# Second attention with fewer waits of TensorE, and local layers whose passes overlap

## The chip, the cores and the metric

The kernel runs on one core of one Trainium2 chip. A core has five engines that work through instruction queues of their own: TensorE (matmuls and turns, that is transposes by an identity matrix; PE in the profile, its weight loads PEld), VectorE (DVE), ScalarE (ACT), GpSimd (POOL) and SyncE (SP, which here only issues DMA transfers). They wait for each other by semaphores. The metric is the time of one execution on the device in microseconds, the median of several runs.

## The reference, cut to what matters

`x` has 4 batches of 1024 tokens with 256 features, all in float32. Four blocks follow one another:

```python
x = x + attention0(context, layernorm(x))       # the context has 154 positions
x = x + experts(layernorm(x))                   # 8 experts, 2 of them for a token
x = x + attention1(layernorm(x), context)       # 16 heads of 12, over 154 positions
x = x + local(layernorm(x))                     # 2 layers; no normalization of x between them

def layer(x):                                   # a layer of local
    q, k, v = split(shift(x) @ wqkv)            # 8 heads of 64; shift: half of the features come
    q, k = rotate(l2norm(q)), rotate(l2norm(k)) # from the token before
    x = x + softmax_in_windows(q, k) @ v @ wo   # a window of 128 and the one before it
    h = layernorm(shift(x)) @ w1 + b1           # w1: 256 x 1364, an a and a gate half of 682
    return x + (a(h) * gelu(gate(h))) @ w2 + b2
```

In the last line of the first part, the `x` that goes into `local` is normalized, and the `x` that it is added to is the one before normalization: it has to be kept, or read again.

## The kernel before, in words

Five stages follow one another, each with a block of its own for every engine: the first attention, the routing of tokens, the experts, then the two that the change touches, `attention1` (line 1335 on) and `local_layers` (line 1795 on). Within a block, the program of each engine is written out by hand: what stands in its queue stands there in the order of the source, and a semaphore is all that moves one engine after another.

**Second attention.** 32 tiles of 128 tokens, each in 4 groups of 4 heads, so 128 groups. GpSimd gathers for each tile the experts' outputs (`gather`, one indirect DMA for each tile, into one of R = 8 buffers), adds them to x (`sums`, line 1503), adds the bias of the projection on the way (line 1507), and takes the inverse deviations. In the prologue it issues all eight gathers, and then does sums and deviations of four tiles. VectorE normalizes a tile, TensorE turns it (`turn_xn`, 1556), projects the queries (1563) and takes the scores of a group (1585). ScalarE exponentiates; TensorE turns the exponentials (`turn`, 1594: two halves of a group, three turns each), VectorE copies them out of PSUM, TensorE multiplies them with the values (`times_v`, 1623) and, a tile later, projects (`project`, 1570). The reciprocals of the sums are spread by GpSimd for two groups at once (`spread`, 1520) and turned by TensorE into the same bank as the exponentials of a group's first half (`turn_r`, 1604). Of that bank VectorE must only read when both are in it:

```python
if k == 0 and g and g % 2 == 0:
    turn_r(g // 2 - 1).then_inc(r_turned, 1)
    pe.wait_ge(r_turned, g // 2)
    pe.sem_inc(turned, 1)
else:
    ins.then_inc(turned, 1)
```

TensorE so waits, in every second group, for its own turn before it says that the bank is ready.

**Local stage.** A loop over 4 passes, one for each batch, with the two layers written out in its body (GpSimd and SyncE loop over the layers as well). A layer has 8 tiles of 128 tokens. Its attention goes tile by tile: queries and keys (`query_key`, 2071), squares and their sums, the power -1/2 on GpSimd (2014), rotation, scores (2105), exponentials (ScalarE, 2326), turns (2121), times values, output projection (2149). Then the feed-forward part in NG = 2 groups of 4 tiles and HC = 6 chunks of the 682 hidden features: for each chunk the gate and a matmuls (2188), Gelu, and a product; after the last chunk of a group the down matmuls (2198, `down`), which VectorE adds to x (`x2_out`, 2556).

Between the layers of a pass the next layer's turns of x, its first queries and keys, and VectorE's `first_tile` already stand within the last feed-forward group. Between two passes they do not. At the end of a pass VectorE waits for all of x, adds the x that was loaded into XR (2626), and SyncE stores all of it (1988, 1 MB) after the loads of the next weights (`load_b`, 1961 on). TensorE and VectorE jump back to the head of their loops (2047). Only there does VectorE wait for the inverse deviations and normalize all eight tiles (2446), TensorE turns them in pairs (2044), ScalarE copies them out of PSUM, and queries, keys and `first_tile` of tile 0 follow. Before the first pass, one transfer brings x, and VectorE waits for it, for the masks and the rotation tables before it reaches the loop.

Of the kernel before, what the change touches and what calls it, by code (L numbers as in the profile page):

```python
# [11 lines left out]
P = 128  # L12
# [1322 lines left out]
def attention1(nc, c, w, scratch):  # L1335
# [10 lines left out]
    with ExitStack() as es:  # L1346
# [20 lines left out]
        fence = sb("fence", [P, 1])  # L1367
        K1 = sb("K1", [P, 2, DC, NCTX])
# [26 lines left out]
        consts = sem("consts")  # L1395
        halves = sem("halves")
# [25 lines left out]
        r_turned = sem("r_turned")  # L1422
# [15 lines left out]
        with nc.Block() as block:  # L1438
            @block.sync
            def _(sp):  # L1440
# [23 lines left out]
                load_x(0)  # L1464
                load_x(1)
                load_keys(0)
                sp.dma_start(cols[:], w["cols1"]).then_inc(consts, 16)
                sp.dma_start(wq[:], w["wq1"]).then_inc(consts, 16)
                sp.dma_start(bo[:], w["bo1"].partition_broadcast(P)).then_inc(consts, 16)
                sp.dma_start(wo[:], w["wo1"]).then_inc(consts, 16)  # L1470
                sp.wait_ge(cleared, 2)
                load_values(0)
                for t in range(2, R):
                    load_x(t)
# [15 lines left out]
            def _(gp):  # L1490
# [5 lines left out]
                def sums(t):  # L1496
# [6 lines left out]
                    gp.tensor_tensor(X2[:, s, :], XA[:, s, :], G[:, s, :], ALU.add).then_inc(x2_ready, 1)  # L1503
                    if t == 0:
                        gp.wait_ge(consts, 64)
# [10 lines left out]
                def spread(k):  # L1516
                    gp.wait_ge(rden_ready, k + 1)
                    if k > 1:
                        gp.wait_ge(r_turned, k - 1)
# [5 lines left out]
                for t in range(R):  # L1525
                    gather(t)
                gp.wait_ge(halves, 2)
                for t in range(4):
                    sums(t)
                    inverse_deviation(t)  # L1530
                for g in range(U):
# [4 lines left out]
                    if u == 0 and n + 4 < NT:  # L1536
                        sums(n + 4)
                    if u == 2 and n + 4 < NT:
# [11 lines left out]
            def _(pe):  # L1550
# [15 lines left out]
                def project(t):  # L1566
                    pe.wait_ge(ot_ready, DC * (t + 1))
                    pe.wait_ge(qt_ready, min(t + 3, NT))
# [20 lines left out]
                def turn(g, k):  # L1589
# [37 lines left out]
                pe.wait_ge(consts, 64)  # L1627
                turn_xn(0)
                queries(0)
                scores(0)  # L1630
                for g in range(U + 4):
# [5 lines left out]
                    if g == U:  # L1637
                        pe.wait_ge(em_kept, 2 * U - 1)
                        turn_r(CHUNKS - 1).then_inc(r_turned, 1)
# [12 lines left out]
            def _(a):  # L1652
# [25 lines left out]

                a.wait_ge(ns_ready, 3)
                keep_xn(0)  # L1680
# [15 lines left out]
            def _(v):  # L1696
# [41 lines left out]
                def keep_r():  # L1738
                    v.wait_ge(r_turned, CHUNKS)
# [999 lines left out]
```

## Time and profile before

| | |
|---|---|
| median of 3 runs | 3304.92 us (3302.53 to 3306.62) |
| profiled execution | 3305.09 us, span in the trace 3303.3 us |
| busy TensorE (matmuls) | 3040.3 us, 92% of the span |
| busy TensorE (weight loads) | 1976.4 us, 60% |
| busy VectorE | 1814.2 us, 55% |
| busy ScalarE | 1537.6 us, 47% |
| busy GpSimd | 640.2 us, 19% |
| mean granted clock of TensorE | 0.966 of full speed |
| load of x into the local stage | 1024 KB, median 7.7 us to landing |
| second set of weights of a local layer | transfers of 1368 and 684 KB (`in_w`) |

A share of the span is a mean over five stages. The second attention runs from about 1170 to 1594 us, the local stage from there to the end, its four passes some 425 us each. So a busy share of 92% leaves 263 us without a matmul over all stages; where they lie is read from the single stages and from the places that the change touches.

### The profile page before, as it was taken

How to read it: one execution, taken by the hardware profiler on the slowest of the kernel's cores; microseconds unless marked ns; L12 is line 12 of the kernel's file. 1: busy time of each engine (PE TensorE's matmuls, PEld its weight loads, DVE VectorE, ACT ScalarE, POOL GpSimd, SP SyncE). 2: the span in 40 equal slices, each digit the busy share in tenths (PEclk: the TensorE clock that was granted, in tenths of full speed). 3: DMA queues.
4: the chain of work that ended last, by engine and by line, in shares of the span. 5: the costliest groups of instructions: out<-in, count | busy, mean ns of one | idle time of the engine just before them, and what ended most of it. 6: DMA issues, size and time to landing. Idle time of an engine off the chain costs nothing.

```text
span 3303.3 us, 54306 instructions
## 1 busy us (share of the span) xinstructions
PE 3040.3 (92%) x18544; PEld 1976.4 (60%) x18545; DVE 1814.2 (55%) x4863; ACT 1537.6 (47%) x4141; POOL 640.2 (19%) x768
## 2 busy tenths in 40 slices
PE   8979999988999979999599998999989999899998
PEld 4557777765666646666365654655646556556564
DVE  5556666652222257777574654756537456375563
ACT  5546666641111135555364552644626446264461
POOL 5511211120000033331130210302103022031220
PEclk9989999998999989999799999999999999999999
DMA  4382322311000021110300002000020000200001
GB/s 130 121 262 58 96 91 61 119 40 29 24 23 22 13 58 35 34 39 15 114 1 28 28 28 67 1 28 28 20 74 1 28 28 1 84 11 28 28 1 67
DMA packets 120902, 162.10 MB, mean 49 GB/s; under 512 B 22707, under 2 KB 108955, under 8 KB 116157
## 3 DMA queue, kind: packets, MB, share of 16 engines
q1 hardware_dynamic: 115836, 140.20, 13.7%
q0 software_dynamic: 4800, 18.49, 1.6%
q8 instruction: 150, 2.46, 0.3%
q14 instruction: 116, 0.94, 0.1%
HBM read 103.95 MB, written 54.71 MB: 48 GB/s over the span
## 4 chain that ended last, share of the span: by engine, by line
PE 24%; DVE 15%; issue 10%; ACT 2%; DMA 1%; DVEq 0%; SPq 0%
PE s_QK L2188 5%; PE s_T L2198 5%; PE s_SC L2188 5%; DVE s_SBE L2501 4%; DVE s_ss L2466 2%; DVE s_RQ L2484 2%; PE s_QK L2071 2%; DVE s_M L2471 2%; DVE s_M L2475 2%; PE s_T L2149 1%; PE s_OB L2166 1%; PE s_SC L2105 1%; PE s_OB L2136 1%; PE s_VB L2083 1%; PE s_VB L2044 1%
## 5 line engine op out<-in xcount | busy, mean ns | idle before, releaser
L2501 DVE CUSTOM_DVE_ANT_0 s_SBE<-s_SC,s_mask,s_rn 128x256 f32<-128x256 f32 x512 | 216.5, 476 | 255.5 <-issue 241.8
L2326 ACT ACTIVATE s_SBE<-s_SBE,s_nm 128x256 f32<-128x256 f32 x512 | 255.2, 504 | 51.9 <-DVE s_nm L2501 51.7
L1676 ACT ACTIVATE s_E<-s_SC,s_mn 128x154 f32<-128x154 f32 x512 | 194.0, 391 | 163.7 <-DVE s_mn L1722 163.7
L2071 PE MATMUL s_QK<-s_wqkv,s_XTA 128*128 128x512 f32 x512 | 257.8, 631 | 7.9 <-ACT s_XTA L2291 7.1
L1246 PE MATMUL s_A<-gate_up,s_XT 128*128 x560 | 254.5, 597 | 2.8 <-ACT s_XT L1299 2.8
L2014 POOL TENSOR_TENSOR s_rn<-s_ssm,s_mhalf 128x16 f32<-128x16 f32 x64 | 185.5, 2899 | 366.9 <-DVE s_ssm L2467 366.9
L2021 POOL TENSOR_TENSOR s_RD<-s_rden,s_ones 128x256 f32<-128x256 f32 x128 | 116.8, 913 | 568.4 <-DVE s_rden L2508 568.4
L943 ACT ACTIVATE s_E<-s_E,s_pm 128x1178 f32<-128x1178 f32 x128 | 162.4, 1270 | 45.9 <-DVE s_pm L1069 45.9
L1305 ACT ACTIVATE s_SG<-s_A 128x512 f32<-128x512 f32 x70 | 41.8, 597 | 296.2 <-PE s_A L1246 296.1
L838 PE MATMUL s_T<-ident,s_E 128*128 128x128 f32 (+1 forms) x1280 | 178.3, 278 | 1.4 <-ACT s_E L943 1.1
L2121 PE MATMUL s_T<-ident,s_SBE 128*128 128x128 f32 x1024 | 143.0, 286 | 36.8 <-ACT s_SBE L2326 36.8
L838 PEld LDWEIGHTS s_T<-ident,s_E 128*128 128x128 f32 (+1 forms) x1280 | 135.8, 137 | 61.2 <-ACT s_E L943 49.5
L1246 PEld LDWEIGHTS s_A<-gate_up,s_XT 128*128 128x128 f32 x560 | 106.0, 192 | 108.8 <-issue 106.0
L1316 DVE COPY s_HT<-s_T 128x512 f32<-128x512 f32 x70 | 48.3, 691 | 222.9 <-PE s_T L1261 222.9
L2198 PE MATMUL s_T<-s_w,s_SBE 114*128 114x256 f32 x768 | 169.7, 379 | 0.0
L2198 PEld LDWEIGHTS s_T<-s_w,s_SBE 114*128 114x128 f32 x768 | 145.2, 190 | 26.5 <-issue 7.8
L2340 ACT COPY s_RB<-s_OB 128x256 f32<-128x256 f32 x128 | 47.7, 372 | 242.3 <-PE s_OB L2140 242.3
L933 ACT COPY s_ET<-s_T 128x512 f32<-128x512 f32 x256 | 137.5, 589 | 46.5 <-PE s_T L838 46.5
L2105 PE MATMUL s_SC<-s_KT,s_QT 64*128 64x256 f32 x1024 | 145.2, 402 | 11.8 <-ACT s_KT L2321 11.8
L1736 DVE COPY s_EM<-s_T 128x384 f32<-128x384 f32 (+1 forms) x256 | 145.6, 570 | 18.2 <-PE s_T L1594 18.1
L2334 ACT COPY s_ET<-s_T 128x512 f32<-128x512 f32 x256 | 138.9, 588 | 21.7 <-PE s_T L2121 14.4
L2071 PEld LDWEIGHTS s_QK<-s_wqkv,s_XTA 128*128 128x128 f32 x512 | 94.9, 204 | 89.5 <-issue 78.5
(319 smaller groups left out, 6554.9 us busy)
## 6 DMA issues: line engine op xcount, KB each, us to landing
scratch_regions<-s_zero SPq DMA_DIRECT2D x32, 516.0 KB, 5.7
s_wqkv<-in_wqkv SPq DMA_DIRECT2D x9, 1536.0 KB, 6.5
s_w<-in_w SPq DMA_DIRECT2D x9, 1368.0 KB
s_X<-in_x SPq DMA_DIRECT2D x64, 128.0 KB, 2.6
gate_up<-in_gate_up SPq DMA_DIRECT2D x8, 1024.0 KB, 19.2
scratch_x<-s_X SPq DMA_DIRECT2D x64, 128.0 KB, 2.1
s_w<-in_w SPq DMA_DIRECT2D x9, 684.0 KB
s_XS<-scratch_x SPq DMA_DIRECT2D x5, 1024.0 KB, 7.7
```

What stands on the lines that cost most here:

```text
L838: ins = pe.transpose(T[n % 2][0:rows, at * P:(at + 1) * P], E[:, j % 2, r, k * P:k * P + rows], ident[:])
L943: a.activation(E[:, j % 2, r, :], E[:, j % 2, r, :], ACT.Exp, scale=-1.0, bias=pm[:, j % 2, r, 2:3], accum_out=den[:, j % 2, r:r + 1]).the ...
L1246: ins = pe.matmul(A[u % 2][:, n, :], XT[:, s % 2, k, :], GU[:, bass.ds(groups[s], 1), (e * DC + k) * 2 + n, :].rearrange("p a n -> p (a n) ...
L1676: a.activation(E[:, g % 2, k, i * NCTX:(i + 1) * NCTX], SC[g % 2][:, k, i * NCTX:(i + 1) * NCTX], ACT.Exp, scale=-1.0, bias=mn[:, g % 2, 2 ...
L1736: v.tensor_copy(EM[:, g % 2, k, 0:width], T[k][:, 0:width]).then_inc(em_kept, 1)
L2014: gp.tensor_tensor(rn[:, n % 2, :, :].rearrange("p h a -> p (h a)"), ssm[:], mhalf[:], ALU.pow).then_inc(rn_ready.sem, 1)
L2071: ins = pe.matmul(QK[:, m * 512:(m + 1) * 512], XTA[:, k, n * P:(n + 1) * P], wqkv[:, k, m * INNER:(m + 1) * INNER], start=(k == 0), stop= ...
L2105: ins = pe.matmul(SC[:, r * 512 + h // 2 * 2 * P:r * 512 + (h // 2 + 1) * 2 * P], QT[rows, pair, :], KT[rows, pair, n:n + 2, :].rearrange( ...
L2188: ins = pe.matmul(a[0:HCW, m * 512:m * 512 + GW], w1[:, k, (1 - m) * HC + ch, :], HN[q % 2][:, k, :], start=(k == 0), stop=(k == DC - 1))
L2198: ins = pe.matmul(T[s // 2][:, s % 2 * D:(s % 2 + 1) * D], UT[:, ch, s * P:(s + 1) * P], w2[:, ch, :], start=(ch == 0), stop=(ch == HC - 1))
L2326: ins = a.activation(E[:, g % 2, h, :], SM[:, g % 2, h, :], ACT.Exp, scale=-1.0, bias=nm[:, g, h:h + 1], accum_out=den[:, g, h:h + 1])
L2501: ins = v.tensor_tensor_reduce(SM[:, g % 2, h, :], SC[:, h % 2 * 512 + h // 2 * 2 * P:h % 2 * 512 + (h // 2 + 1) * 2 * P], mask[:, min(n, ...
```

## The change

In `attention1`:
- `turn_r`'s semaphore is gone. The turn of the reciprocals itself counts up `turned`, without a wait on TensorE; `spread` and `keep_r` wait for counts of `turned` instead.
- On GpSimd the prologue issues two gathers, then for each of four tiles the sum, the inverse deviation and one more gather, then the last two gathers, then the bias of four tiles, which was within `sums` (`with_bias`).
- SyncE loads in another order, and the constants are waited for apart (columns, query weights, the rest). VectorE normalizes tile 0 before the columns are there. ScalarE does an exponential of one column first.

In `local_layers`:
- Before the loop: x of the first pass comes in four loads of two tiles, with what tile 0 needs between them; each pair is normalized, turned and copied by itself, and tile 0 goes to the end of its rotation ahead of the masks and of the other tiles' tables.
- For later passes: x is normalized in place in XS in the last feed-forward group of the pass before, pair by pair, turned there (`turn_xs`) and copied; queries, keys and `first_tile` of the next pass stand before the down matmuls of that group, as they do between layers. The statistics of the next x move to the first group of layer 1. In the last pass all of this is done as well, on an x that is loaded again and not used.
- The x that is added at the end is added in that first group too, and the last `x2_out` writes the sum of all straight to XR. The result is stored in four pieces; the next weights are loaded between the second and the third.
- GpSimd and SyncE loop over passes, with two layers written out. ScalarE does an exponential of one column at the start of a layer.

```diff
@@ attention1, GpSimd
-                for t in range(R):
-                    gather(t)
+                gather(0)
+                gather(1)
                 gp.wait_ge(halves, 2)
                 for t in range(4):
                     sums(t)
                     inverse_deviation(t)
+                    gather(t + 2)
+                for t in range(6, R):
+                    gather(t)
+                for t in range(4):
+                    with_bias(t)
@@ attention1, TensorE
                     if k == 0 and g and g % 2 == 0:
-                        turn_r(g // 2 - 1).then_inc(r_turned, 1)
-                        pe.wait_ge(r_turned, g // 2)
-                        pe.sem_inc(turned, 1)
-                    else:
-                        ins.then_inc(turned, 1)
+                        ins = turn_r(g // 2 - 1)
+                    ins.then_inc(turned, 1)
@@ local_layers, SyncE
-                    sp.wait_ge(final.sem, final.now(b, 0))
-                    sp.dma_start(out[bass.ds(b * SEQ, SEQ), :].rearrange("(n p) d -> p n d", p=P), XR[:]).then_inc(stored.sem, 16)
...
+                        for j in range(N // 2):
+                            if j == N // 4:
+                                sp.wait_ge(w2_done.sem, w2_done.now(i, N - 1))
+                                load_b((l + 1) % DEPTH)
+                            if l + 1 == DEPTH:
+                                sp.wait_ge(x2_ready.sem, x2_ready.now(i, j))
+                                sp.dma_start(out[bass.ds(b * SEQ + 2 * j * P, 2 * P), :].rearrange("(n p) d -> p n d", p=P),
+                                             XR[:, 2 * j:2 * j + 2, :]).then_inc(stored.sem, 16)
@@ local_layers, TensorE
+                def turn_xs(b, j):
+                    pe.wait_ge(xa_ready.sem, xa_ready.now(b, j))
+                    if j:
+                        pe.wait_ge(xa_kept.sem, xa_kept.now(b, j - 1))
+                    turn_pair(XS, 2 * j, xa_turned)
...
                         values(0)
+                        if l == 0:
+                            pe.wait_ge(x2_ready.sem, x2_ready.prev(i, N // 2 - 1))
                         turn_qk(0)
...
+                                if 0 < ch < 5 and q + 1 == NG and l + 1 == DEPTH:
+                                    turn_xs(b + 1, ch - 1)
-                            if q == NG - 1 and l + 1 < DEPTH:
+                            if q == NG - 1:
                                 at(u_ready, NG * HC - 2)
...
                                 query_key(0, 0)
@@ local_layers, VectorE
+                def norm_pair(j):
+                    for n in (2 * j, 2 * j + 1):
+                        ins = v.tensor_scalar(XS[:, n, :], XS[:, n, :], mv[:, n, 0:1], rs[:, 1, n:n + 1], ALU.subtract, ALU.mult)
+                    ins.then_inc(xa_ready.sem, 1)
...
                                     at(x1_turned, N - 1)
+                                    if l + 1 == DEPTH:
+                                        v.wait_ge(xr_loaded.sem, xr_loaded.now(b, 0))
+                                        for k in range(NG):
+                                            step(v.tensor_tensor(X[:, k * S:(k + 1) * S, :], X[:, k * S:(k + 1) * S, :], XR[:, k * S:(k + 1) * S, :], ALU.add))
...
+                                if l + 1 == DEPTH and q == 0 and ch == 3:
                                     v.wait_ge(xs_loaded.sem, xs_loaded.now(b + 1, 0))
-                                    x_stats(i + 1)
+                                    x_stats(b + 1)
+                                if l + 1 == DEPTH and q == NG - 1 and ch < 2:
+                                    v.wait_ge(rs_ready.sem, rs_ready.now(b + 1, 0))
+                                    norm_pair(2 * ch)
+                                    norm_pair(2 * ch + 1)
...
-                            ahead = q == NG - 1 and l + 1 < DEPTH
+                            ahead = q == NG - 1
                             for p in range(2):
-                                if ahead:
+                                if ahead and (p == 0 or l == 0):
                                     at_pass[0] = i + 1
                                     first_tile() if p == 0 else scale_k(0)
...
-                    v.wait_ge(x2_ready.sem, x2_ready.now(b * DEPTH + DEPTH - 1, N // 2 - 1))
-                    v.wait_ge(xa_turned.sem, xa_turned.now(b, 11))
-                    v.wait_ge(xr_loaded.sem, xr_loaded.now(b, 0))
-                    v.tensor_tensor(XR[:], X[:], XR[:], ALU.add).then_inc(final.sem, 1)
```

GpSimd at the start of the second attention, before (IX holds the indices, XA the loaded x, X the sum of both, RD the spread reciprocals):

```order
L1494 DMA s_G<-scratch_ys,s_IX 128x256 x8
L1503 TENSOR_TENSOR s_X<-s_XA,s_G 128x256
L1507 TENSOR_TENSOR s_XB<-s_X,s_bo 128x256
L1512 TENSOR_TENSOR s_rs<-s_mv,s_eps 128x1
L1514 TENSOR_TENSOR s_rs<-s_rs,s_mhalf 128x1
```

The same place in the changed program; after these rows come two more tiles in the same way, and then the second piece:

```order
L1498 DMA s_G<-scratch_ys,s_IX 128x256 x2
L1507 TENSOR_TENSOR s_X<-s_XA,s_G 128x256
L1519 TENSOR_TENSOR s_rs<-s_mv,s_eps 128x1
L1521 TENSOR_TENSOR s_rs<-s_rs,s_mhalf 128x1
L1498 DMA s_G<-scratch_ys,s_IX 128x256
L1507 TENSOR_TENSOR s_X<-s_XA,s_G 128x256
```

```order
L1498 DMA s_G<-scratch_ys,s_IX 128x256 x3
L1514 TENSOR_TENSOR s_XB<-s_X,s_bo 128x256 x4
L1507 TENSOR_TENSOR s_X<-s_XA,s_G 128x256
L1514 TENSOR_TENSOR s_XB<-s_X,s_bo 128x256
L1527 COPY s_RD<-s_rden 128x128
```

The first sum stands behind two gathers, where it stood behind eight. The first copy into RD stands behind the same gathers, sums and deviations as before.

TensorE at the end of a pass, before (T holds the down matmuls' sums, VB the bank for turns and values):

```order
L2198 MATMUL s_T<-s_w,s_SBE 128x256 x13
L2064 REGISTER_ALU
L2205 REGISTER_ALU
L2044 MATMUL s_VB<-ident,s_X 128x128 x4
L2198 MATMUL s_T<-s_w,s_SBE 128x256 x6
L2064 REGISTER_ALU
L2205 REGISTER_ALU
L2044 MATMUL s_VB<-ident,s_X 128x128 x4
L2047 REGISTER_ALU
L2047 COMPARE_AND_BRANCH
```

The same place in the changed program, from the last gate and a matmuls on:

```order
L2244 MATMUL s_SC<-s_RQ,s_w 114x512 x4
L2120 REGISTER_ALU
L2120 ISA
L2127 MATMUL s_QK<-s_wqkv,s_XTA 128x512 x4
L2120 ISA
L2254 MATMUL s_T<-s_w,s_SBE 128x256 x5
L2120 REGISTER_ALU
L2254 MATMUL s_T<-s_w,s_SBE 128x256 x7
L2120 REGISTER_ALU
L2254 MATMUL s_T<-s_w,s_SBE 128x256 x12
L2114 REGISTER_ALU
L2114 COMPARE_AND_BRANCH
```

The next pass's first queries and keys now stand ahead of the 24 down matmuls, the turns are gone from between these, and the jump stands right behind the last of them.

## Rows read from the trace of the kernel before

**Rows 1.** Windows: stretch, length, busy PE, PEld, DVE, ACT, POOL, clock, DMA, GB/s.
```profile
1200.00:1590.00 390.00, 370.60 (x3243) 258.20 (x3239) 286.49 (x643) 227.99 (x1091) 110.19 (x204) 1.00 0.10 29
1594.00:1620.00 26.00, 0.00 (x0) 0.00 (x0) 7.97 (x28) 1.28 (x1) 2.04 (x5) 0.55 0.74 255
1620.00:1637.00 17.00, 13.46 (x40) 6.79 (x40) 7.61 (x14) 5.18 (x12) 2.90 (x1) 0.80 0.61 145
2038.00:2050.00 12.00, 8.62 (x24) 4.74 (x24) 2.46 (x8) 3.24 (x8) 0.00 (x0) 0.62 0.54 178
3256.00:3278.00 22.00, 22.00 (x60) 9.81 (x59) 9.78 (x24) 5.42 (x10) 1.83 (x2) 1.00 0.01 1
```

**Rows 2.** Waits of TensorE, 1200 to 1590: total us, times, longest.
```profile
PE s_T L1594 <- PE s_T L1604: 10.4, 33, 0.4
PE s_Y L1556 <- PE s_T L1604: 8.9, 29, 0.3
```

**Rows 3.** Timeline of TensorE, one tile: start, us, instruction, idle before and releaser.
```profile
1565.62 1.03 PE L1570 MATMUL s_Y<-s_wo,s_OT 128*128 128x256 f32 x4
...
1574.81 0.55 PE L1594 MATMUL s_T<-ident,s_E 128*128 128x128 f32 x3
1575.19 0.27 PE L1604 MATMUL s_T<-ident,s_RD 128*128 128x128 f32 x1
1575.77 0.52 PE L1594 MATMUL s_T<-ident,s_E 128*128 128x128 f32 x3 [0.30 <-PE s_T L1604]
...
1578.12 1.03 PE L1570 MATMUL s_Y<-s_wo,s_OT 128*128 128x256 f32 x4
```

**Rows 4.** Timeline of GpSimd and TensorE at the second attention's start.
```profile
1172.27 1.02 POOL L1494 DMA_INDIRECT s_G<-scratch_ys,s_IX  x1 [0.65 <-DVE s_IX L1752]
...
1182.61 0.73 POOL L1503 TENSOR_TENSOR s_X<-s_XA,s_G 128x256 f32<-128x256 f32 x1
...
1198.11 0.29 POOL L1520 COPY s_RD<-s_rden 128x128 f32<-128x128 f32 x1 [0.49 <-DVE s_rden L1729]
...
1200.61 0.27 PE L1604 MATMUL s_T<-ident,s_RD 128*128 128x128 f32 x1
```

**Rows 5.** Timeline at the local stage's start; below, a group of the page.
```profile
1602.95 2.71 DVE L2425 BATCH_NORM_STATS2 s_st<-s_XS 128x6 f32<-128x256 f32 x8 [3.10 <-DMA s_XS<-scratch_x]
...
1620.18 1.11 PE L2044 MATMUL s_VB<-ident,s_X 128*128 128x128 f32 x4 [26.55 <-DVE s_X L2446]
...
1637.44 1.16 PE L2105 MATMUL s_SC<-s_KT,s_QT 64*128 64x256 f32 x8
...
L2014 POOL TENSOR_TENSOR s_rn<-s_ssm,s_mhalf 128x16 f32<-128x16 f32 x64 | 185.5, 2899 | 366.9 <-DVE s_ssm L2467 366.9
```

**Rows 6.** Timeline of TensorE between two layers and between two passes.
```profile
1817.22 3.60 PE L2071 MATMUL s_QK<-s_wqkv,s_XTA 128*128 128x512 f32 x8
...
1838.38 1.13 PE L2105 MATMUL s_SC<-s_KT,s_QT 64*128 64x256 f32 x8
...
2018.35 7.93 PE L2198 MATMUL s_T<-s_w,s_SBE 114*128 114x256 f32 x36
...
2057.87 1.13 PE L2105 MATMUL s_SC<-s_KT,s_QT 64*128 64x256 f32 x8
```

**Rows 7.** TensorE's loop branch (ns: least, median, most); VectorE around its own.
```profile
L2047 PEldq COMPARE_BRANCH  x4: 83/6494/6789, 2030.3 to 3289.8; - x4
...
2030.96 2.29 DVE L2626 TENSOR_TENSOR s_XR<-s_X,s_XR 128x2048 f32<-128x2048 f32 x1 [0.92 <-PE s_VB L2044]
2037.57 2.67 DVE L2446 TENSOR_SCALAR s_X<-s_XS,s_mv,s_rs 128x256 f32<-128x256 f32 x8 [4.31 <-issue]
```

**Rows 8.** Timeline of ScalarE in the second layer.
```profile
1842.51 1.28 ACT L2326 ACT_TABLE_LOAD   x1
```

**Rows 9.** Timeline of SyncE's queue at the end.
```profile
3288.99 0.33 SPq L1961 DMA_DIRECT2D s_w<-in_w  x1
...
3292.79 0.41 SPq L1988 DMA_DIRECT2D y<-s_XR  x1
```

More of the change, by code:

```diff
@@ L1765, in _ @@
                     key_blocks(v, 0, *part)
-                for t in range(2):
-                    tile_stats(t)
-                    tile_norm(t)
+                tile_stats(1)
+                tile_norm(1)
                 lowest(0)
@@ L1939, in local_layers @@
         x2_ready = sig("x2_ready", N // 2)
-        final = sig("final", 1)
-        stored = sig("stored", 1, 16)
+        stored = sig("stored", N // 2, 16)
         NCONST = 2
-        dve = Steps(sem("dve_steps"), DEPTH * (N + 1 + 3 * NG))
+        dve = Steps(sem("dve_steps"), DEPTH * (N + 1 + 3 * NG) + 2 * NG - NG)
         statted = sem("statted")
         first_turns = sem("first_turns")
+        first_x = [sem(f"first_x{j}") for j in range(4)]
+        first_w = sem("first_w")
+        first_gains = sem("first_gains")
+        first_statted = sem("first_statted")
+        first_stats = sem("first_stats")
+        first_sums = sem("first_sums")
+        first_rstd = sem("first_rstd")
+        first_step = sem("first_step")
+        warmed = sb("warmed", [P, 1])
         mask_turned = sem("mask_turned")
@@ L2007, in inverse_deviations, with layer @@
                     gp.tensor_tensor(rs[:, 1, :], rs[:, 0, :], mhalf[:, 0:N], ALU.pow).then_inc(rs_ready.sem, 1)
-                inverse_deviations(0)
-                with gp.Fori(0, BATCH * DEPTH) as i:
+                for j in range(4):
+                    pair = slice(2 * j, 2 * j + 2)
+                    gp.wait_ge(first_stats, j + 1)
+                    gp.tensor_tensor(rs[:, 0, pair], mv[:, pair, 1], eps[:, 0:2], ALU.add).then_inc(first_sums, 1)
+                    gp.wait_ge(first_sums, j + 1)
+                    gp.tensor_tensor(rs[:, 1, pair], rs[:, 0, pair], mhalf[:, 0:2], ALU.pow).then_inc(first_rstd, 1)
+                gp.sem_inc(pool_sum, 1)
+                gp.sem_inc(rs_ready.sem, 1)
+                def layer(i, then):
                     def inverse_norms(n):
@@ L2030, in _ @@
                             inverse_norms(n + 2)
-                    inverse_deviations(i + 1)
+                    if then is not None:
+                        inverse_deviations(then)
+                with gp.Fori(0, BATCH) as b:
+                    layer(b * DEPTH, None)
+                    layer(b * DEPTH + 1, b + 1)
             @block.tensor
             def _(pe):
-                for q in (xa_turned, qk_done, v_done, q_turned, k_turned, scored, ep_turned, eo_turned, av_done,
+                for q in (xa_turned, x2_turned, qk_done, v_done, q_turned, k_turned, scored, ep_turned, eo_turned, av_done,
                           y_done, x1_turned, mean_done, var_done, g_done, a_done, w2_done):
@@ new lines, in scaled_k @@
+                def scaled_k(n):
+                    v.tensor_tensor(heads(RQ[:, 1, :]), heads(RQ[:, 1, :]), rn[:, n % 2, HL:, :].to_broadcast([P, HL, HDL]),
+                                    ALU.mult).then_inc(k_ready.sem, 1)
+                first_pair(0)
+                v.sem_inc(statted, 1)
+                v.sem_inc(stats.sem, 1)
+                v.wait_ge(first_gains, 32)
+                v.tensor_tensor(RT[:, 0, :, :], turns[:, 0, :, :], gains[:], ALU.mult).then_inc(first_turns, 1)
@@ new lines, in _, with first @@
+                first_pair(1)
+                v.wait_ge(sq_done.sem, sq_done.now(0, 0))
+                def first(ins):
+                    ins.then_inc(first_step, 1)
+                    v.wait_ge(first_step, 1)
+                squares_of(first)
+                v.wait_ge(first_turns, 1)
+                rotate(0)
+                v.wait_ge(qk_read.sem, qk_read.now(0, 0))
+                v.tensor_tensor(RQ[:], M1[:], M2[:], ALU.add).then_inc(q_ready.sem, 1)
+                first_pair(2)
```

228 lines of the change are left out of this document (128 added, 100 removed).

## Prediction, made before the changed kernel ran

> **What bounds the kernel now.** I read the windows first, then the waits of TensorE, then the timeline at the places that the diff touches. In the second attention TensorE is busy for 370.60 of 390 us at a granted clock of 1.00, while VectorE has 286.49 and ScalarE 227.99 [rows 1]. The 19.4 us that are missing are all there in the waits: 33 waits of a turn and 29 of a normalized tile's turn, 10.4 and 8.9 us, each for the turn that stands just ahead on the same engine [rows 2]. Nothing else makes TensorE wait. The reader is to see that a tile takes 12.50 us from one projection to the next [rows 3], and that this is the sum of what TensorE issues. So this stage is bound by TensorE's own order, and a wait taken out of it is time won, until another engine is late.
>
> The local stage is different. TensorE stands still for 26.55 us before its first turn [rows 5], and the clock is granted at 0.55 while it does [rows 1]. Between two layers of a pass the way from the last gate matmul to the first scores of the next layer is 1838.38 - 1817.22 = 21.16 us, with the 3.60 us of the next layer's first queries and keys at its start. Between two passes the same way, from the first down matmul to the scores, is 2057.87 - 2018.35 = 39.52 us [rows 6]. There the last layer ends, x is added, the loop jumps back, x is normalized, turned and projected, and only then do scores start; and in the stretch after the jump the clock is granted at 0.62 [rows 1]: the lower of 1.2 and 2.4 GHz for three quarters of it.
>
> **The change part by part.** The sum is made against the profiled execution's 3305.09 us (span 3303.3 and 1.8 around it); the median of the runs shown is 3304.92, so the two are one.
>
> 1. Attention, no wait for its own turn. From the turn of the reciprocals to the next turn it is 1575.77 - 1575.19 = 0.58 us; from the first turn of E to that of the reciprocals, three turns on, 0.38, so 0.13 each [rows 3]. Without the wait the next turn can follow after 0.12, and 0.46 go, 62 times [rows 2]: 28.5 us. The idle time alone, 19.3, is the lower bound of a full gain; the pipelining of the turn that is counted as busy makes up the rest. Below that only if another engine is late: per 12.50 us tile VectorE has 286.49/390 x 12.50 = 9.2 us of work, ScalarE 7.3 [rows 1], and a tile would take 11.6. Both fit. I take 28.5; ends 14 (half of it, if VectorE's order is late) and 29.
>
> 2. Attention's start. The first sum ran at 1182.61, behind eight gathers that began at 1172.27, 1.29 us each [rows 4]. Now it stands behind two, at about 1172.3 + 2.6 + a landing, near 1175.5: 7 us earlier. But eight gathers, five sums, five bias adds and four inverse deviations all still stand ahead of the first spread of the reciprocals on GpSimd, which ran at 1198.11 after only 0.49 us of waiting [rows 4]. They now wait in between: for a landing and for the statistics of three tiles, each a way to VectorE and back. I put the spread at 1198.5 to 1199.5. TensorE's turn of the reciprocals, at 1200.61 before [rows 4], waits for it. So of 7 us I count 1.5; ends 7 and -1.
>
> 3. First pass of the local stage. Before, one load brings all of x (first statistics at 1602.95, after a wait of 3.10), and masks, rotation tables and all eight tiles come before the first turn at 1620.18; the first scores are at 1637.44 [rows 5]. Now x comes in pairs, and tile 0 goes ahead to its rotation while the others follow. What ends last then is VectorE's queue: it has 7.97 + 7.61 = 15.6 us of work from 1594 to 1637 [rows 1], none of which goes. Starting near 1600.6 (a quarter of the load takes three quarters of the 3.10 away at most), and waiting four times for GpSimd (I put 1 us to each) and some 4 us for the first queries and keys at the lower clock (3.60 for such a piece at the full one [rows 6]), it is through near 1624. GpSimd's 2.9 us power for tile 0 (L2014 in [rows 5]) stands behind the last pair and is ready then too. Values, turns and one more query half, about 6 us, put the scores at 1630: 7.5 us less; ends 4 and 11.
>
> 4. The three ways between passes. What stays is the way between two layers, 21.16; two pairs of x are turned ahead of the downs in place of behind them, which is a microsecond at most (four turns take 1.11 [rows 5]). Added is the jump. TensorE's compare-and-branch of the loop takes 6.49 us at the median, and VectorE stands 4.31 us for "issue" after its last add [rows 7]. Both now lie on the path, since values and scores stand right behind them; part of TensorE's runs under downs that are still queued, and VectorE's under TensorE's. With 2 us of it seen, and 1 for the clock that falls in the gap, the way is 24.2 us: 39.5 - 24.2 = 15.3 won, three times 46. Ends: a way of 21 (the jump hidden), 18.5 won each, and one of 33 (6.5 behind 4.3, and the clock), 6.5 won each.
>
> The page "Advanced Engine Details and Errata" of the Trainium skill (Control Flow Timing) gives a compare-and-branch as about 108 ns. The row shows 6.49 us for this one [rows 7], so the measured value stands; by the page's figure the way would be near 20.5 us and this part near 57. The same page (ISA Cache) says that an engine holds only a few blocks of instructions, 128 KB on TensorE, which would fit a loop body that must be fetched anew; no row shows the fetch itself, and nothing here is worked out from it.
>
> 5. ScalarE's exponential table. Between layers it is loaded in 1.28 us ahead of the first exponentials [rows 8]; now it is loaded at the layer's start, under the values' matmuls. TensorE waits for these exponentials, VectorE's chain for the next tile does not, so half: 4 x 0.64 = 2.5; ends 0 and 5.
>
> 6. The end. Before, x is added (2.29 us [rows 7]), then 1 MB is stored behind the 2 MB of weights that nobody needs; a load issues at 3288.99 and the store at 3292.79 [rows 9], and the end is at 3303.3, so the store takes 10.5 us to its end. Now the last pass also projects a first tile of a pass that does not exist (3.60 us ahead of the downs [rows 6]). The loads then start near 3292.8, and the last two quarters of the output stand behind them on SyncE's queue. Half a megabyte less behind them makes up 2 to 2.5 of the 10.5. Cost 1; ends 0 and 3.
>
> Moved work that I cost at nothing: the pass's own x added back (2.29 us [rows 7]) and the next pass's statistics (2.71 us [rows 5]) lie on VectorE in the first feed-forward group, the norms of the pairs (2.67 us [rows 7]) in the second. Their cover is TensorE's gate and down matmuls: in the second group of the last pass it is busy for 22.00 of 22 us, VectorE for 9.78 [rows 1], so 12 us are free there. Were the cover gone, each would show in full, 7.7 us a pass, 23 over the three ways.
>
> Sum: 28.5 + 1.5 + 7.5 + 46 + 2.5 - 1 = 85. 3305.1 - 85 = 3220.
>
> **The rivals.**
> - VectorE takes over in the attention. For it: its work per tile is 80% of the new period, in a fixed order with TensorE. Against it: in the rows it is TensorE that is waited for. Half of part 1 goes: 3234.
> - Both jumps are seen in full, one behind the other. For it: TensorE needs VectorE's scaled keys, which now stand behind VectorE's own jump. Against it: VectorE's jump can begin before TensorE's ends. Won is 6.5 in place of 15.3, three times: 26 less, 3246.
> - The jump is quick, because it starts before the weight loads, and TensorE finds its code there: 3 x 3.2 more, and a little of part 3's and 5's upper ends: 3209. Against it: of the loop's four branches only the shortest takes 83 ns, and the median 6.49 us [rows 7]. The page of the Trainium skill named above would come out here too.
> - Slower: the clock. If after each jump TensorE stayed at 1.2 GHz through the first tiles, each stretch of work would take twice its time; from 28 us of full-speed work per boundary on, 3 x 28 eats the 85, and twice that gives 3390. Today the stretches of 12 and 17 us right after longer idle times already have a mean of 0.62 and 0.80 [rows 1], so that the clock is back within them; this speaks against it.
> - The start of the attention is no rival of its own: that its first part gives nothing is within part 2.
>
> **How the numbers follow.** The forecast has 0.70 (own range 3204 to 3238), VectorE 0.09, the jumps in full 0.10, the quick jump 0.08, the clock 0.03. So faster by over 0.2% (what a measurement of this kernel can tell, 6.6 us) has 0.96, within it 0.01, slower 0.03. The range takes in the quick jump and the jumps in full, each with a margin for the bounds of parts 2, 3 and 5: 3198 to 3254.
>
> **What would show it.** Part 1: no wait for L1604's turn in the waits, and a projection every 11.6 us; if it is 12 or more, VectorE or ScalarE is named as releaser. Part 2: the first sum near 1175.5, and a long wait of TensorE for GpSimd's spread near 1199. Part 3: first scores some 36 us after the stage's first load rather than 40. Part 4: from the last gate matmul to the scores 22 to 27 us, and the branch's length. Part 6: the last store behind the weights. If TensorE shows long waits for VectorE inside the feed-forward groups, the work that I cost at nothing is what I had wrong.

## The result, and the profile after

The changed kernel took 3222.56 us (median of 4 runs, 3221.51 to 3225.6) against 3305.36 us for the kernel before. The ratio is 0.9752, with a 95% interval of 0.9735 to 0.9769. 3220 had been forecast. The profiled execution has a span of 3219.4 us in place of 3303.3, so 83.9 us less. Where they went is read at the places of the rows ahead of the prediction.

**Second attention.** Windows of the changed kernel, with the columns of [rows 1]: the attention and, read further down, the start of the local stage. Below them stands the same view of two ways between passes, for TensorE alone (busy, clock, DMA share, GB/s):

```profile
1196.00:1558.00 362.00, 360.16 (x3261) 260.54 (x3261) 282.45 (x650) 227.96 (x1090) 112.63 (x210) 1.00 0.11 31
1569.00:1598.00 29.00, 16.05 (x42) 8.32 (x42) 13.63 (x29) 6.76 (x14) 5.54 (x7) 0.65 0.71 237
...
1999.50:2004.00 4.50, 4.50 (x10) 0.50 0.81 229
2400.70:2408.30 7.60, 4.63 (x19) 1.00 0.83 267
```

TensorE is busy for 360.16 of 362 us, where 19 of 390 us were missing [rows 1]; VectorE, at 282.45, is still behind it. The waits of [rows 2] are gone; of TensorE's waits from 1195 to 1580 these are left, all of them at the two ends of the stretch:

```profile
PE s_VB L2096 <- DVE s_XS L2498: 9.7, 1, 9.7
PE s_T L1616 <- POOL s_RD L1527: 2.4, 1, 2.4
PE s_QK L2110 <- DMA s_wqkv<-in_wqkv: 1.8, 1, 1.8
PE s_Y L1585 <- DVE s_OT L1763: 0.5, 1, 0.5
```

The timeline of TensorE, for two projections in mid-stage and one turn of the reciprocals (L1616):

```profile
1510.40 1.03 PE L1585 MATMUL s_Y<-s_wo,s_OT 128*128 128x256 f32 x4
1521.92 1.03 PE L1585 MATMUL s_Y<-s_wo,s_OT 128*128 128x256 f32 x4
...
1552.92 0.27 PE L1616 MATMUL s_T<-ident,s_RD 128*128 128x128 f32 x1
1553.03 0.49 PE L1609 MATMUL s_T<-ident,s_E 128*128 128x128 f32 x3
```

A tile takes 11.52 us where it took 12.50, and the next turn follows the reciprocals' after 0.11 us, not 0.58 [rows 3].

**Its start.** GpSimd's gathers, first sum and first spread, and TensorE's turn of it:

```profile
1171.30 1.01 POOL L1498 DMA_INDIRECT s_G<-scratch_ys,s_IX  x1 [0.67 <-DVE s_IX L1765]
...
1175.14 0.72 POOL L1507 TENSOR_TENSOR s_X<-s_XA,s_G 128x256 f32<-128x256 f32 x1 [1.55 <-DMA s_G<-scratch_ys,s_IX]
...
1197.44 0.28 POOL L1527 COPY s_RD<-s_rden 128x128 f32<-128x128 f32 x1
...
1197.78 0.33 PE L1616 MATMUL s_T<-ident,s_RD 128*128 128x128 f32 x1 [2.40 <-POOL s_RD L1527]
```

From the first gather the first sum now stands at 3.84 us (10.34 before), but the turn at 26.48 (28.34 before) [rows 4].

**The local stage.** TensorE's timeline from the last projection of the attention to the first scores, and then over the first way between passes, with VectorE's last sum and first scaled keys:

```profile
1558.46 1.13 PE L1585 MATMUL s_Y<-s_wo,s_OT 128*128 128x256 f32 x4 [0.46 <-DVE s_OT L1763]
1569.34 1.09 PE L2096 MATMUL s_VB<-ident,s_XS 128*128 128x128 f32 x4 [9.74 <-DVE s_XS L2498]
...
1586.39 1.12 PE L2096 MATMUL s_VB<-ident,s_XS 128*128 128x128 f32 x4 [8.48 <-DVE s_XS L2498]
...
1597.92 1.13 PE L2161 MATMUL s_SC<-s_KT,s_QT 64*128 64x256 f32 x8
...
1980.29 3.60 PE L2127 MATMUL s_QK<-s_wqkv,s_XTA 128*128 128x512 f32 x8
1983.72 10.53 PE L2254 MATMUL s_T<-s_w,s_SBE 114*128 114x256 f32 x48
1994.29 0.69 DVE L2651 TENSOR_TENSOR s_XR<-s_T,s_X 128x512 f32<-128x512 f32 x1 [3.70 <-PE s_T L2254]
...
1998.75 0.69 DVE L2532 TENSOR_TENSOR s_RQ<-s_RQ,s_rn 128x512 f32<-128x512 f32 x1 [3.77 <-issue]
1999.49 1.12 PE L2148 MATMUL s_T<-ident,s_RQ 128*128 128x128 f32 x4 [3.07 <-DVE s_RQ L2532]
...
2003.95 1.88 PE L2161 MATMUL s_SC<-s_KT,s_QT 64*128 64x256 f32 x8
```

From the last projection to the first scores it is 39.46 us; before it was 44.95 (the projection then began at 1592.49). The ways between passes are 23.66 us here and 21.49 and 21.39 at the next two, against 39.52 [rows 6]. VectorE at the stage's start, from its first statistics of x to tile 0's keys:

```profile
1566.26 0.75 DVE L2504 BATCH_NORM_STATS2 s_st<-s_XS 128x6 f32<-128x256 f32 x2 [0.52 <-DMA s_XS<-scratch_x]
...
1572.55 0.43 DVE L2539 TENSOR_TENSOR s_RT<-s_turns,s_gains 128x256 f32<-128x256 f32 x1 [3.36 <-DMA s_turns<-in_turns]
1573.28 0.75 DVE L2504 BATCH_NORM_STATS2 s_st<-s_XS 128x6 f32<-128x256 f32 x2 [0.30 <-DMA s_XS<-scratch_x]
...
1578.57 1.22 DVE L2517 TENSOR_REDUCE s_ss<-s_SQ 128x16 f32<-128x1024 f32 x1 [2.43 <-ACT s_SQ L2360]
...
1591.80 0.69 DVE L2532 TENSOR_TENSOR s_RQ<-s_RQ,s_rn 128x512 f32<-128x512 f32 x1 [0.31 <-DVE s_RT L2557]
```

TensorE's jump and, below it, VectorE's, in the columns of [rows 7], and SyncE's queue at the end, to set beside [rows 9]:

```profile
L2114 PEldq COMPARE_BRANCH  x4: 83/3374/3499, 1990.3 to 3202.6; - x4
L2559 DVEq COMPARE_BRANCH  x4: 60/68/73, 1994.4 to 3206.6; - x4
```

```profile
3206.53 0.36 SPq L1985 DMA_DIRECT2D s_w<-in_w  x1
...
3208.89 1.23 SPq L2026 DMA_DIRECT2D y<-s_XR  x2
```

TensorE's jump begins at 1990.3, while its down matmuls are still queued to 1994.2, and takes 3.4 us; it is over before they are. What the reader is to see in the way is VectorE: its last sum ends at 1994.98, its next instruction starts 3.77 us later, and TensorE waits 3.07 us for it. VectorE's branch itself is on record with 0.06 to 0.07 us; the stand comes behind it and has no instruction of its own ("issue": nothing that the profile shows was waited for).

Between two layers of a pass, where neither TensorE nor VectorE jumps, TensorE's last turns of x and the values behind them (first pass, the way is 21.22 us):

```profile
1793.31 0.65 PE L2096 MATMUL s_VB<-ident,s_X 128*128 128x128 f32 x4 [0.86 <-DVE s_X L2651]
1794.79 1.96 PE L2139 MATMUL s_VB<-s_wqkv,s_XTA 128*128 128x512 f32 x4 [0.83 <-ACT s_XTA L2351]
```

| stretch | before | after | won | forecast |
|---|---|---|---|---|
| first gather to first turn of the reciprocals | 28.34 | 26.48 | 1.9 | 1.5 |
| from there to the last projection | 391.88 | 360.68 | 31.2 | 28.5 |
| last projection to first local scores | 44.95 | 39.46 | 5.5 | 7.5 |
| three ways between passes | 118.25 | 66.54 | 51.7 | 46 |
| last queries to the end | 25.43 | 26.82 | -1.4 | -1 |
| ahead of the first gather | 1172.27 | 1171.30 | 1.0 | 0 |
| the rest: the eight layers themselves, by difference | | | -6.0 | 2.5 |

### The profile page after: what moved, and what is told of

Its sections match the earlier page's. It is cut to its first block, busy times and chain, and to the rows that moved or that the text cites. A ratio compares the mean times of both kernels' runs of the same rounds, so it can differ in the third digit from the quotient of the medians.

```text
span 3219.4 us, 53978 instructions
## 1 busy us (share of the span) xinstructions
PE 3020.5 (94%) x18504; PEld 1968.9 (61%) x18505; DVE 1804.0 (56%) x4813; ACT 1531.4 (48%) x4128; POOL 634.3 (20%) x766
## 4 chain that ended last, share of the span: by engine, by line
PE 26%; DVE 14%; issue 9%; ACT 1%; DVEq 0%; DMA 0%; POOL 0%; SPq 0%; ACTq 0%; POOLq 0%
PE s_QK L2244 6%; PE s_T L2254 5%; PE s_SC L2244 5%; DVE s_SBE L2596 4%; PE s_QK L2127 2%; DVE s_ss L2517 2%; DVE s_RQ L2580 2%; DVE s_M L2526 2%; DVE s_M L2522 2%; PE s_T L2205 2%; PE s_SC L2161 1%; PE s_OB L2192 1%; PE s_VB L2139 1%; PE s_OB L2222 1%; DVE s_rv L2632 1%
## 5 line engine op out<-in xcount | busy, mean ns | idle before, releaser
L2177 PE MATMUL s_T<-ident,s_SBE 128*128 128x128 f32 x1024 | 135.3, 276 | 31.1 <-ACT s_SBE L2390 31.1
L2161 PEld LDWEIGHTS s_SC<-s_KT,s_QT 64*128 64x128 f32 x1024 | 88.9, 187 | 90.6 <-issue 78.9
```

What stands on the lines that cost most here:

```text
L2161: ins = pe.matmul(SC[:, r * 512 + h // 2 * 2 * P:r * 512 + (h // 2 + 1) * 2 * P], QT[rows, pair, :], KT[rows, pair, n:n + 2, :].rearrange( ...
```

## The experiments

Ways and stretches that an expectation names are counted from the start of the last gate matmul (0.4 us ahead of the queries) or from the last of the projection's four matmuls (0.75 us behind the first).

**TensorE's wait put back.**

```diff
-                        ins = turn_r(g // 2 - 1)
-                    ins.then_inc(turned, 1)
+                        turn_r(g // 2 - 1).then_inc(r_turned, 1)
+                        pe.wait_ge(r_turned, g // 2)
+                        pe.sem_inc(turned, 1)
+                    else:
+                        ins.then_inc(turned, 1)
```

> The changed kernel with TensorE's wait for its own turn back in the second attention (the reciprocals' turn counts a semaphore of its own, TensorE waits for it and only then counts up the bank). Theory: each of the 62 waits holds up a TensorE that is busy for 360 of 362 us, so all of it shows: the traces of before and after differ by 31.2 us over this stretch, and the time goes from 3222.6 to about 3253.5 (3250 to 3256). Rival: only the idle time that the profile of before books to these waits (19.3 us) comes back, the rest was a difference of other things: about 3242. Other rival: VectorE had become the bound and the wait is nearly free: under 3235.

3258.84 us (3254.91 to 3261.27), 36.3 more than the changed kernel and above the expected band. Its waits, 1197 to 1590:

```profile
PE s_T L1610 <- PE s_T L1620: 10.4, 33, 0.4
PE s_Y L1570 <- PE s_T L1620: 9.0, 29, 0.3
PE s_T L1620 <- POOL s_RD L1528: 3.7, 1, 3.7
```

The 62 waits are back with 19.4 us of idle time, as in [rows 2], and the stretch from the first turn of the reciprocals to the last matmul of the projection is 394.85 us against 361.43: 33.4 us, 0.54 per wait. So more was lost than the idle time that the profile booked to the waits, and both rivals fall. The other 3 us of the median are not of this edit: in its profile the ways between passes came to 24.65, 22.69 and 23.53 us against 24.10, 21.92 and 21.81.

**GpSimd's prologue of before.**

```diff
-                gather(0)
-                gather(1)
+                for t in range(R):
+                    gather(t)
                 gp.wait_ge(halves, 2)
                 for t in range(4):
                     sums(t)
+                    with_bias(t)
                     inverse_deviation(t)
-                    gather(t + 2)
-                for t in range(6, R):
-                    gather(t)
-                for t in range(4):
-                    with_bias(t)
```

> The changed kernel with GpSimd's prologue of before in the second attention: eight gathers, then sum, bias and deviation of four tiles. Theory: the first sum moves back by 7 to 8 us, but TensorE then waits for the spread of the reciprocals less, so only 1.9 us of it are seen (28.34 us from the first gather to the first turn of the reciprocals before, 26.48 after): about 3224.5. Rival: the start decides, all 7 us come back: 3229.5. In the trace: from the first gather to the first turn of the reciprocals some 28.3 us.

3228.59 us (3226.05 to 3230.49): 6.0 more, so the time alone would have spoken for the rival. The trace speaks for the theory: from the first gather to the first turn of the reciprocals it is 28.35 us, 1.87 more. Most of what else is longer lies where this kernel is the same as the changed one: the ways between passes were 23.79, 23.80 and 23.89 us, 3.7 together, and the start of the local stage 1.2. One of these ways in the trace of this run, TensorE's timeline, and then a window of it (busy, clock, DMA share, GB/s):

```profile
2002.19 0.66 PE L2144 MATMUL s_T<-ident,s_RQ 128*128 128x128 f32 x4 [3.03 <-DVE s_RQ L2528]
2002.68 3.29 PE L2123 MATMUL s_QK<-s_wqkv,s_XTA 128*128 128x512 f32 x4
```

```profile
2002.68:2006.00 3.32, 3.32 (x8) 0.55 0.70 245
```

The same wait of 3 us can leave the clock at 1.00 (2.4 GHz) or bring it to 0.50 (1.2 GHz), as the changed kernel's windows above show side by side (2400.70 and 1999.50); where it falls, the way is 2 us longer. That the edit made it fall here more often than there is not shown.

**No early exponential.** The line that warms the table at the start of a layer is left out.

```diff
-                        a.activation(warmed[:], ident[:, 0:1], ACT.Exp)
                         keep_v(0)
```

> The changed kernel without the exponential of one column at the start of each local layer, so that the table is loaded ahead of the first exponentials as before. The forecast's step 5 says +2.5 us (3225). Theory after the traces: VectorE's chain for the next tile (squares' sums, rotation, scaled keys) is as long as the exponentials with the table load; from the first scores to the second tile's scores it was 14.45 us before and 14.15 after, so 0.3 us a layer, and 8 layers give 0.5 to 2.5: 3223 to 3225. Rival: the load at the layer's start delays ScalarE's copy of the values or the squares, and without it the kernel is faster: 3220 or less.

3222.52 us (3217.59 to 3225.61), no difference. In the trace of the first pass's second layer TensorE waits 3.44 us for the first exponentials in place of 2.01, but the second tile's scores come 14.58 us behind the first's where they came 14.15 behind: of 1.4 us, 0.43 arrives. In the other three second layers 0.20, 0.15 and 0.46 arrive, and in the first layers the wait is 2.01 either way. That is 1.2 us in all, which these runs can't tell from none.

**Scaled keys ahead of VectorE's jump.** GpSimd takes one inverse norm more behind its loop, and the first keys are scaled ahead of the loop.

```diff
-                                if ahead and (p == 0 or l == 0):
+                                if ahead:
                                     at_pass[0] = i + 1
                                     first_tile() if p == 0 else scale_k(0)
...
-                        if l == 0:
-                            scale_k(0)
                         mask_max(0)
```

> The changed kernel with VectorE's scaled keys of the next pass's tile 0 ahead of the last sum of a pass and so ahead of VectorE's jump (as between two layers); GpSimd takes one more inverse norm behind its loop. Theory: what is left of the gap between passes is VectorE: it stands 3.75 us for issue behind its jump, and TensorE waits 3.07, 2.97 and 2.96 us for the scaled keys, while its own jump (3.4 us) is over before its queued down matmuls are. With the keys ahead these waits go, 9 us, and in the first of the three passes the clock does not fall (another 2 us): 3211 to 3214, and the ways from the last gate matmul to the scores come to 18 to 19 us. Rival: TensorE's jump or the wait for the values' copy is next and takes most of it: 3219 or more, ways of 20.5 and up.

3206.88 us (3205.82 to 3209.34): 15.7 less, and more than expected. The ways are 18.82, 18.74 and 19.07 us. VectorE and TensorE at the first of them:

```profile
1992.90 0.69 DVE L2656 TENSOR_TENSOR s_XR<-s_T,s_X 128x512 f32<-128x512 f32 x1 [3.10 <-PE s_T L2256]
...
1994.62 1.04 PE L2150 MATMUL s_T<-ident,s_RQ 128*128 128x128 f32 x8
...
1997.30 1.13 PE L2163 MATMUL s_SC<-s_KT,s_QT 64*128 64x256 f32 x8
...
1998.62 0.06 DVE L2599 MEMSET s_fence<- 128x1 f32 x1 [5.02 <-PE s_SC L2163]
```

All eight turns stand in one piece, TensorE has no wait left in the way, and VectorE behind its jump waits for TensorE. So the jump is out of the path, and the rival (TensorE's own jump next) is refuted. The ways are 11.2 us shorter together than in the changed kernel's profile: three waits of 3 us, and 2.2 for the clock, which fell in the first way there and does not fall in a gap that is not there. The other 4.5 us of the median are not in this stretch of the two profiles; a clock that falls in more of the ways in other executions of the changed kernel would give them, which is not shown.

**Weights loaded behind the first scores.** For layer 0 of each pass; none any more for the pass that does not exist.

```diff
-                load_b(0)
                 with sp.Fori(0, BATCH) as b:
...
+                        if l == 0:
+                            sp.wait_ge(w2_done.sem, w2_done.prev(i, N - 1))
+                            sp.wait_ge(scored.sem, scored.now(i, 0))
+                            load_b(0)
...
-                            if j == N // 4:
+                            if j == N // 4 and l == 0:
```

> The changed kernel with the second set of weights for a pass's first layer loaded only behind that pass's first scores, and no longer for the pass that does not exist. Theory of step 4 of the forecast: the jump is long because weights are loaded beside it; then VectorE's stand behind its jump (3.75 us) shrinks to 2 us or less, each way between passes loses the same and the clock stays up there (ways 19.5 to 20.5), and the end is 2 to 3 us earlier without 2 MB ahead of the last stores: about 3213. Rival: the jump takes what it takes, loads or not: VectorE's 3.7 us stay, the ways stay at 21.8 to 24, and only the end is won: 3219 to 3221.

3204.19 us (3202.95 to 3206.0), beside a kernel before that took 3302.12 on this chip: 97.9 us less than it, where the changed kernel is 82.8 less. VectorE at the jump:

```profile
1993.96 0.69 DVE L2654 TENSOR_TENSOR s_XR<-s_T,s_X 128x512 f32<-128x512 f32 x1 [3.69 <-PE s_T L2257]
1997.14 0.69 DVE L2535 TENSOR_TENSOR s_RQ<-s_RQ,s_rn 128x512 f32<-128x512 f32 x1 [2.49 <-issue]
```

SyncE's queue at the end:

```profile
3195.60 4.76 SPq L2029 DMA_DIRECT2D y<-s_XR  x2
```

The stand shrinks from 3.77 to 2.49 us: a third of it came from the loads, two thirds are there without them, so each theory had a part. TensorE waits 1.51 us, the clock stays, and the ways are 20.66, 20.57 and 20.55. The larger part neither side had at its size: from the last gate matmul to the end it is 17.82 us in place of 27.25, 9.4 less where 2 to 3 had been expected. With the weights out of SyncE's queue, the last stores wait for nothing but the sums.

**Passes written out on VectorE.**

```diff
-                with v.Fori(0, BATCH) as b:
+                for b in range(BATCH):
```

> The changed kernel with the four passes written out on VectorE alone, so that this engine has no jump; the scaled keys stay where they were, first in the next pass. Theory: the 3.75 us that VectorE stands before them are the jump's. Without it they run right behind the last sum, TensorE waits for them for less than 0.5 us, and the ways fall to 18.5 to 19.5, as with the keys ahead of the jump: about 3208. Rival: VectorE's instructions must be fetched from memory either way, and the stand stays or comes elsewhere: 3218 or more.

3210.74 us (3209.66 to 3211.82, two runs). The stand is gone, with the weights loading beside it as in the changed kernel, and the ways are 18.77, 18.63 and 18.63:

```profile
1993.95 0.69 DVE L2651 TENSOR_TENSOR s_XR<-s_T,s_X 128x512 f32<-128x512 f32 x1 [3.70 <-PE s_T L2254]
1994.56 0.68 DVE L2532 TENSOR_TENSOR s_RQ<-s_RQ,s_rn 128x512 f32<-128x512 f32 x1
```

So the stand is the jump's, and not that of the instructions behind it. The time is 91.4 us under the kernel before on its chip, where the keys ahead of the jump gave 98.2 with ways as short. In the traces the eight layers take 1530.5 us in place of 1526.8. TensorE is idle in them for 60.5 us, not more than there (62.8), so no other stand that TensorE would wait for took the jump's place; the clock is at 0.50 for 68 us of them in place of 51. That the edit made the clock so is not shown.

**One pair of tiles ahead of tile 0's squares,** on the kernel with the keys ahead:

```diff
                 first_pair(1)
+                first_pair(2)
                 v.wait_ge(sq_done.sem, sq_done.now(0, 0))
...
-                first_pair(2)
                 first_pair(3)
```

> The kernel with the keys ahead of the jump, and in its first local pass tiles 4 and 5 normalized ahead of tile 0's squares. Theory: VectorE's queue sets the first scores (it is idle for 2.4 us before the squares' sums and then works off tile 0 and two pairs, each with a wait of 1.1 us for GpSimd); one pair in that hole brings the last pair, and with it GpSimd's inverse norms and the scores, 2 to 2.5 us forward: from the last projection to the first scores 36.3 in place of 38.6, about 3204.5. Rival: that pair's load is not there yet, and all behind it is later: 39 or more, 3207 or more.

35.01 us from the projection to the first scores in place of 38.59, so the hole was there and is worth 3.6 us. The time, 3204.46 us (3203.99 to 3205.34; before, 3302.12), does not show it: it is as far under the kernel before as the kernel with the keys alone is.

**First spread ahead of the bias sums of tiles 1 to 4,** on the same kernel:

```diff
-                for t in range(4):
-                    with_bias(t)
+                with_bias(0)
...
+                    if g == 1:
+                        for t in range(1, 5):
+                            with_bias(t)
```

> The kernel with the keys ahead of the jump, and in the second attention the bias sums of tiles 1 to 4 behind GpSimd's first spread of reciprocals. Theory: TensorE waits 2.4 us for that spread, which stands behind four bias sums of 0.7 us; with one ahead it comes 2.8 us earlier, and from the first gather to the first turn of the reciprocals it is 24.1 in place of 26.5: about 3204.5. Rival: VectorE's reciprocals or the bias of a later tile come next, and under 1 us is won: 3206 to 3207.

23.72 us from the first gather to the turn, 2.8 less, as expected. The time is 3204.51 us (3203.35 to 3205.51). The local stage's start took 1.8 us back in its profile: TensorE waited 1.70 us for the weights of the first queries and keys, and these ran for 6.56 us, where it was 0.83 and 5.76 with the keys alone.

**Put together.** First the keys and the loads, then all four.

> The two that moved the local stage, together: scaled keys ahead of VectorE's jump, and the first layer's second weights loaded behind the first scores, none for the pass that does not exist. Theory: the ways between passes are TensorE's own (18.7 us, VectorE's jump is hidden with or without the loads beside it), so of the loads' effect only the end is left, where 9.4 us were won (27.25 to 17.82 from the last gate matmul): some 9 us under the kernel with the keys alone, 3194 to 3198. Rival: the jump's way and the end share a cause (SyncE's queue), and the two do not add up: 3200 or more.

3199.79 us (3197.49 to 3203.5), with ways of 19.30, 19.27 and 19.04 and the end at 17.82. 7.1 under the keys alone, where 9 had been expected, and between the bands of theory and rival: inconclusive on how far the two add up.

> The same with the third pair ahead of tile 0's squares and the first spread ahead of the bias sums of tiles 1 to 4. By the stretches of their traces these are worth 3.6 us (first projection of the local stage to its first scores) and 2.8 us (first gather to first turn of reciprocals), so 6.4 us under its neighbour here: 3188 to 3192. Rival: the medians of the two, each 2.4 us under the kernel with the keys alone in a run on other chip time where the kernel before was 2.9 us shorter as well, say that neither is worth anything: within 2 us of its neighbour. Then the clock at the local stage's start takes back what is won.

3193.96 us (3189.84 to 3195.66), 5.8 under its neighbour on the same chip and above the expected band. In its trace 2.2 us come from the start of the local stage and 0.8 from the spread, 3.0 of the 6.4 that the single runs had shown; why they add up to less is open. Against the kernel before, 3305.53 in these runs, the ratio is 0.9661 (0.9648 to 0.9674): the fastest version here.

## Why the prediction was right, and which terms were not

The forecast of 3220 was 2.6 us from the median. Its terms were off in both directions, by up to 8.5 us, and that so little is left of it is luck. Parts 1 and 2 were right in their mechanism; parts 3, 4 and 6 were not in all of it.

1. Attention: right, somewhat low (28.5 against 31.2, and 33.4 when the wait was put back, on a bound of 29). The mechanism was the forecast's, a wait of a busy engine for its own last instruction, of which the profile books only some 60% as idle. VectorE did not take over.
2. Start: right (1.9 in place of 1.5), and for the reason given, GpSimd's spread, for which TensorE now waits 2.40 us.
3. First local pass: 5.5 in place of 7.5. VectorE's queue was what ended last, as forecast, but it was through 34.0 us behind the last projection, where the forecast had 31.5. What was mis-sized is what it waits for ahead of tile 0's squares: 6.1 us (3.36 for the load of tile 0's rotation table, 0.30 for a load of x, 2.43 for the squares, whose queries and keys ran 5.29 us at first at the lower clock), where some 4 had been put. Moving one pair into the hole ahead of the squares gave 3.6 us.
4. Ways between passes: 51.7 in place of 46. The step that failed is the jump's size and its engine. It was priced at 6.49 us on TensorE with 2 us seen; TensorE's took 3.4 us, wholly under queued matmuls, while VectorE's 3.77 us were on the path. Keys ahead of the jump, and no jump on VectorE, each show it. Why TensorE's jump was 6.49 us before and 3.37 after, no run shows. That loads beside a jump lengthen it is shown for VectorE (2.49 without). For TensorE it is open: with the loads later its median was 3.80 us. The base was mis-sized too. The way between two layers, 21.16 us, was to stay, and to be the bound for a hidden jump; with the jump out of the path the ways are 18.3 to 18.6 us from the same point. Between two layers TensorE also turns two pairs of x (0.60 us each) and waits twice for the last of them (0.86 and 0.83 us, the last rows ahead of the table). Between passes these 2.9 us are gone, where a microsecond at most had been put for them and not taken off. Against that, the stand was seen with 3.0 us in place of 2, and the clock fell in one way of three, 2.2 us, where each was charged 1; the rival of the clock came to no more than that.
5. Exponential table: the waits shrank as forecast; that half of it would arrive was too much. A tenth to a third does in the trace, 1.2 us in all, and the time does not show it.
6. End: 1.4 against 1, but the part that the change had kept was the large one: the weights for no pass cost 9.4 us, behind which the last stores stood.

Not in the sum: the layers grew by 6 us. 3.6 of them lie in the four second layers, in whose last group two more pairs of turns now stand (0.6 us each): TensorE is busy there for 4.8 us more. Of the rest, 1.4 lie in the first layer behind the way in which the clock fell; what is left was not traced. The work that was moved under the feed-forward matmuls of the second layers made TensorE wait for nothing: it is idle there for 27.8 us in place of 28.9, and from 1958 to 1980, the last chunks of the first pass, it is busy for 22.00 of 22 us.

## What to carry to other kernels

An engine's wait for itself costs more than its idle time, where the engine is the bound: count instruction to instruction, from the start of the one to the start of the next. A loop's jump is a cost of the first engine whose work behind it is waited for; let what others wait for stand ahead of the jump. Loads for a pass that does not come belong behind the last stores, or nowhere.

## What was not expected of the hardware

A gap of 3 us in TensorE's work is one that the clock sometimes survives: behind waits of 3.07 us and of 2.97 us in one execution, at the same place in the program, it was granted at 0.50 and at 1.00. Each fall in a way costs 2 us here. The clock also falls inside the layers, where no single wait of TensorE is longer than 2.0 us: in the kernel with the keys ahead of the jump, the first layer of the first pass takes 180.13 us at a mean clock of 0.98, that of the last pass 178.43 at 1.00. So edits worth 2 to 3 us are not to be read from a median of 4 runs: three of the runs above had their effect in the trace, and not, or not in that size, in the time.
